# Routed experts of three batches: masked tiles against unmasked runs of 128 sorted rows, in two passes over the output's halves

## The chip, the cores and the metric

The kernel runs on one core of a Trainium2 chip. A core has TensorE (PE in the profile, with the loading of its stationary operand as PEld), VectorE (DVE), ScalarE (ACT), GpSimd (POOL) and SyncE (SP); matmuls read SBUF and write PSUM, which has eight banks of 512 f32 for each of 128 partitions. The metric is the device time of one execution in microseconds (us), as the median of several runs. Lower is better.

## The reference

The input x is [4, 256, 256]: four batches of 256 rows. Three parts follow one another, each on the normalised rows and added to x:

```python
x = x + attention(layernorm(x), wq, wk, wv, wo)     # 16 heads of 128, 4 key heads, 4 of 8 key chunks chosen for a row
x = x + cross_attention(ctx_512, ctx_512, masks, layernorm(x), Wq, bq, Wk, bk)
x = x + ffn(layernorm(x), weight, scale, expert_masks, router_w)

# ffn: each row goes to one of 32 experts
probs = softmax(einsum('bsd,ed->bse', x, router_w))
top1_w, top1_idx = max(probs), argmax(probs)
w_scaled = clip(round(weight / 0.5), -1, 1) * scale[:, None]
for e in range(32):
    y = einsum('bsi,oi->bso', x, w_scaled * expert_masks[e])
    out = where(top1_idx == e, y * top1_w, out)
```

An expert's weight is a ternary matrix of 256 x 256 times a mask of its own. There are 1,024 rows, so 32 to an expert on average.

## The kernel before

The attention goes through 32 steps: for each batch 8 steps (four key heads, two steps each with two heads). TensorE runs one step's scores while ACT, DVE and POOL work on the softmax of the step before and on the rotation of a later one. The steps are written out by hand for the first and the last batch and run in a loop for the two between; every engine has its own list of instructions, in which the order is that of the code, and waits for others by semaphores. The cross attention and the routing of a batch are done beside the attention of the next one; for the last batch they stand alone at the end.

The ffn is done on rows sorted by expert. The rows of the first three batches (768 rows, `NA` = 6 tiles of 128) are sorted in the last batch's steps: a one-hot of the expert, counts by triangular matmuls, a place for each row (`sort_places`), an indirect write of the rows to their places (`scatters`, POOL) and a read back in sorted order (`read_back`, SP). POOL normalises the sorted rows (`normalise_pair`, L401), TensorE transposes them (`transpose_sorted`, L1343), and ACT and DVE split them into a high and a low fp16 part (`sorted_hi` L559, `sorted_lo` L978).

Multiplying them goes by segments. A segment is a pair of a tile and an expert that has rows in it: 32 experts, and 5 more for the experts at the borders of tiles (`SEGS` = 37). For a segment DVE compares the experts of the tile's rows with the segment's (`sorted_masks`, L973, all 37 in a row) and multiplies the tile's four parts (high and low, two halves of the features) by that mask (`stage`, L587), into one of 22 buffers. To have the experts of sorted rows along the columns, DVE counts them (L946), TensorE spreads the counts (`sort_columns`, L1333) and ACT copies them (`expT`). TensorE then adds four matmuls with the masked tile as stationary and the expert's 256 outputs as moving operand to the tile's sums (`multiply`, L1365), which start from zero (L1356). Every sum is in row order at the end. Where in a tile and at which expert a segment stands is a number in `seg_i`, which an engine loads into its registers (`load_seg`, L262).

How far DVE stages and TensorE multiplies by which point of the last batch's routing is set by two tables, `STAGED_AT` and `MULTIPLIED_AT`: DVE's list has 2, 5, 9, 13 and 17 tiles before five such points, TensorE's 2, 9, 10, 14, 16 and 17 segments; the rest is done beside the last batch's experts.

The last batch (256 rows, 2 tiles) is sorted without going through memory, by a permutation as a matmul (L1400), and multiplied in another form (`last_segment`, L1422). There the expert's half of 128 outputs is the stationary operand and the moving one is a window of 256 columns of `last_x`, 128 sorted rows with their high and low parts side by side, from the expert's first row on. Nothing is masked: what an expert writes beyond its own rows the next expert writes over, and the tiles' columns have as much empty room behind them. An expert that begins in an earlier tile is done first at the tile's start (`edge`). The outcome is transposed, two columns to a row; DVE adds these (L1071), TensorE turns the sums (L1439), and `finish` (L1003, L587) applies the row's weight and adds it to x. POOL writes the rows to their places in the output (L427).

`ot_lo`, `times_cos` and others all go through one helper, so that L587 is in the profile the line of every plain two-operand instruction of DVE. L1191 is the attention's output, L1171 the transposes of probabilities, L1180 and L1181 their product with the values, L1088 and L1305 the last batch's transposes and routing logits, L630 its normalised rows, L821 its logits as DVE takes them.

## Time and profile before

| | |
|---|---|
| median of 3 runs | 344.36 us (343.11 to 344.75) |
| profiled execution | 345.17 us, span 342.7 us |
| PE, busy share of the span | 306.6 us (89%) |
| DVE | 232.5 us (68%) |
| ACT | 226.7 us (66%) |
| POOL | 189.5 us (55%) |
| chain that ended last | PE 54%, DVE 17%, ACT 14%, issue 10% |
| mean granted clock of TensorE | 0.971 |

The span runs from the first to the last instruction that the profile shows; the execution's own time has 2.5 us more. "Issue" is time in which an engine waited for nothing that the profile shows. A busy PE is not PE at its peak, since matmuls overlap and their ends are modelled: four matmuls that follow one another closely have a shorter distance from start to start than one of them takes. The clock granted to TensorE is 1.0 for 2.4 GHz and 0.5 for 1.2 GHz; a number between is a mean over a stretch.

### The profile page before, as it was taken

How to read it: one execution, taken by the hardware profiler on the slowest of the kernel's cores; microseconds unless marked ns; L12 is line 12 of the kernel's file. 1: busy time of each engine (PE TensorE's matmuls, PEld its weight loads, DVE VectorE, ACT ScalarE, POOL GpSimd, SP SyncE). 2: the span in 40 equal slices, each digit the busy share in tenths (PEclk: the TensorE clock that was granted, in tenths of full speed). 3: DMA queues.
4: the chain of work that ended last, by engine and by line, in shares of the span. 5: the costliest groups of instructions: out<-in, count | busy, mean ns of one | idle time of the engine just before them, and what ended most of it. 6: DMA issues, size and time to landing. Idle time of an engine off the chain costs nothing.

```text
span 342.7 us, 7209 instructions
## 1 busy us (share of the span) xinstructions
PE 306.6 (89%) x2183; PEld 267.4 (78%) x2184; DVE 232.5 (68%) x874; ACT 226.7 (66%) x618; POOL 189.5 (55%) x196
## 2 busy tenths in 40 slices
PE   8898899999999989999998999999599976688991
PEld 3576789889889978988888889888498866467880
DVE  3577667855457778667667885758768739898142
ACT  2778999797867887886888697868558664120000
POOL 6566575785647856636687465645526870112062
PEclk9999999999999999999999999999789999789996
DMA  8994024426000000000000000000001220002020
GB/s 239 377 381 92 2 44 81 75 54 123 0 2 0 4 0 2 1 0 0 0 0 0 0 0 2 0 3 2 0 2 47 77 69 0 3 0 65 2 92 31
DMA packets 6252, 16.01 MB, mean 47 GB/s; under 512 B 784, under 2 KB 3024, under 8 KB 6224
## 3 DMA queue, kind: packets, MB, share of 16 engines
q0 software_dynamic: 2192, 7.28, 9.0%
q1 hardware_dynamic: 3728, 7.90, 6.6%
q10 hardware_dynamic: 304, 0.49, 0.5%
q8 instruction: 14, 0.23, 0.3%
q14 instruction: 14, 0.11, 0.1%
HBM read 17.73 MB, written 2.13 MB: 58 GB/s over the span
## 4 chain that ended last, share of the span: by engine, by line
PE 54%; DVE 17%; ACT 14%; issue 10%; DMA 2%; DVEq 1%; POOL 1%; SPq 0%; ACTq 0%
PE banks L1145 9%; PE banks L1180 8%; PE banks L1162 6%; PE banks L1422 4%; ACT pp L495 4%; PE banks L1191 4%; PE banks L1181 4%; PE banks L1151 3%; PE banks L1160 3%; PE banks L1365 3%; PE banks L1171 3%; ACT qs L451 3%; DMA experts<-in_wq_dram 2%; PE banks L1138 2%; ACT oT_hi L444 2%
## 5 line engine op out<-in xcount | busy, mean ns | idle before, releaser
L322 POOL TENSOR_TENSOR qs<-qs,tab_sb 128x512 f32<-128x512 f32 (+1 forms) x48 | 54.1, 1126 | 44.4 <-ACT qs L451 44.4
L1180 PE MATMUL banks<-pp,values 128*128 128x256 f32 x128 | 41.5, 407 | 7.0 <-ACT pp L495 5.6
L325 POOL TENSOR_TENSOR qs<-qs 128x512 f32<-128x512 f32 x32 | 41.6, 1300 | 10.4 <-DVE qs L587 6.5
L450 ACT ACTIVATE qs<-banks 64x512 f32<-64x512 f32 (+1 forms) x48 | 25.2, 524 | 28.8 <-PE banks L1145 25.1
L1162 PE MATMUL banks<-kt,qs 128*128 128x264 f32 x128 | 42.5, 414 | 0.0
L1191 PE MATMUL banks<-w_hi,oT_hi 128*128 128x256 f32 x128 | 38.4, 300 | 2.5 <-DVE oT_lo L587 2.5
L382 POOL TENSOR_TENSOR experts<-experts,tern_h 128x512 f16<-128x512 f16 (+1 forms) x32 | 38.8, 1216 | 1.8 <-DVE tern_h L699 1.8
L1191 PE MATMUL banks<-w_hi,oT_lo 128*128 128x256 f32 x128 | 35.7, 279 | 0.0
L1191 PE MATMUL banks<-w_lo,oT_hi 128*128 128x256 f32 x128 | 35.7, 279 | 0.0
L587 DVE TENSOR_TENSOR oT_lo<-banks,oT_hi 128x512 fp32r<-128x512 f32 x32 | 22.1, 690 | 16.1 <-ACT oT_hi L444 16.1
L521 ACT ACTIVATE pp<-pp,small 128x256 f32<-128x256 f32 x64 | 32.2, 503 | 0.0
L502 ACT ACTIVATE pp<-banks,small 128x128 f32<-128x128 f32 x64 | 23.5, 368 | 12.5 <-DVE small L724 12.4
L504 ACT ACTIVATE pp<-banks,small 128x256 f32<-128x256 f32 x64 | 30.6, 479 | 0.0
L724 DVE CUSTOM_DVE_ANT_1 banks<-banks,small 128x256 f32<-128x256 f32 x64 | 26.1, 449 | 5.9 <-DVE small L720 5.9
L1180 PEld LDWEIGHTS banks<-pp,values 128*128 128x128 f32 x128 | 19.8, 194 | 11.5 <-ACT pp L495 8.4
L729 DVE RECIPROCAL small<-small 128x4 f32<-128x4 f32 x32 | 5.7, 177 | 33.9 <-ACT pp L504 33.8
L1145 PE MATMUL banks<-xnT_hi,w_hi 128*128 128x256 f32 x128 | 27.0, 293 | 1.6 <-DVE w_lo L616 0.8
L1160 PE MATMUL banks<-kt,qs 128*128 128x128 f32 x128 | 26.8, 291 | 1.8 <-issue 1.8
L1171 PE MATMUL banks<-con_all,pp 128*128 128x128 f32 x192 | 26.5, 274 | 2.0 <-ACT pp L521 1.9
L495 ACT ACTIVATE pp<-banks 128x768 f32<-128x768 f32 x31 | 25.2, 813 | 4.1 <-PE banks L1171 3.5
L1181 PEld LDWEIGHTS banks<-pp,values 128*128 128x128 f32 x128 | 24.9, 194 | 3.6
L1191 PEld LDWEIGHTS banks<-w_hi,oT_hi 128*128 128x128 f32 x128 | 24.2, 189 | 2.7 <-issue 2.7
(224 smaller groups left out, 871.0 us busy)
## 6 DMA issues: line engine op xcount, KB each, us to landing
experts<-in_masks_dram POOLq DMA_DIRECT2D x8, 512.0 KB, 6.6
experts<-in_wq_dram SPq DMA_DIRECT2D x4, 512.0 KB, 13.1
xscore<-scratch_rows SPq DMA_DIRECT2D x4, 264.0 KB, 4.0
experts<-in_wo_dram SPq DMA_DIRECT2D x2, 512.0 KB, 12.7
spill<-in_wo_dram SPq DMA_DIRECT2D x2, 512.0 KB, 12.0
rows<-in_x_dram SPq DMA_DIRECT2D x1, 768.0 KB, 13.7
experts<-in_wk_dram SPq DMA_DIRECT2D x1, 512.0 KB, 4.6
tab_sb<-in_tables_dram SPq DMA_DIRECT2D x1, 512.0 KB, 8.6
```

The costliest lines, as they stand in the source:

```text
L322: nc.gpsimd.tensor_tensor(sw, sw, (sin_sb if width == 1 else sinq_sb)[:, :].unsqueeze(1).to_broadcast([P, width, S]), ALU.mult).then_inc(s ...
L325: nc.gpsimd.tensor_tensor(dst, dst, sw, ALU.add).then_inc(rotation_done, 1)
L382: nc.gpsimd.tensor_tensor(e_ap, e_ap, tern_h[:, :], ALU.mult).then_inc(experts_ready, 1)
L495: nc.scalar.activation(pT[:, :, :], sc[:, 2 * qq:2 * qq + 2, 0:384], ACT.Copy).then_inc(probsT_ready, 1)
L521: last_i = nc.scalar.activation(probs[:, h, P:384], probs[:, h, P:384], ACT.Copy, scale=rsum[q][:, 2 + h:3 + h])
L1145: i = mm(proj[:, bk, h * S:(h + 1) * S], w(f"Q{g}", a)[:, kc * 512 + hh * D:kc * 512 + (hh + 1) * D], (xnT_hi if c == 0 else xnT_lo)[:, kc ...
L1160: mm(bk[:, 0:P], qt[:, q, h, 0:P], kt[:, g % 2, 0:P], start=True, stop=False)
L1162: mm(bk[:, P:P + S + NCH], qt[:, q, h, P:S], kt[:, g % 2, :], start=True, stop=False)
L1171: i = nc.tensor.transpose(sc[:, 2 * q + h, n * P:(n + 1) * P], probs[:, h, n * P:(n + 1) * P], id_sb[:, :])
L1180: mm(ot[:, h * S:(h + 1) * S], values[:, 0, g * D:(g + 1) * D], pT[:, h, 0:S], start=True, stop=False)
L1181: i = mm(ot[:, h * S + P:(h + 1) * S], values[:, 1, g * D:(g + 1) * D], pT[:, h, S:384], start=False, stop=True)
L1191: i = mm(y[:, t, :], (oT_hi, oT_lo)[a][:, h, t * P:(t + 1) * P], w(f"O{l // 2}", c)[:, hh * H:(hh + 1) * H], start=(l == 0 and h == 0 and ...
```

## The change

The first three batches' experts get the form that the last batch has. The sorted rows are kept as `sorted_tiles`: for each tile 128 rows with high and low part side by side and as many empty columns behind them, which POOL clears (`pads`, once, in the last batch's step 6). An expert takes 128 rows from its first row on, without a mask, into `wide_flat`, which is six banks of PSUM, one for each tile. Since six banks hold only half of the outputs, there are two passes (`sorted_times`, of which n below 37 is the first): outputs 0 to 127, and when DVE has read these (`sorted_sums`), 128 to 255. Two matmuls make a segment of a pass. `sorted_sums` adds high and low and leaves the sums transposed in SBUF; when both passes are done, twelve transposes turn them into rows in the three first banks, where `finish` takes them. The masks, the masked tiles, their buffers and tables, and the experts' columns with their matmuls, copies and counts go. The last batch's experts go by halves too, each with its own sums.

```diff
...
-HALVES = (4, 6)
-STAGED_AT = {"product": 2, "x1": 5, "exp": 9, "std": 13, "logits": 17, "perm": 17}
-MULTIPLIED_AT = {"product": 2, "rows": 9, "logits": 10, "counts": 14, "perm": 16, "starts": 17}
+HALVES = (6, 3)
+TIMES_AT = {"product": 2, "rows": SEGS, "logits": SEGS, "counts": SEGS + 6, "perm": SEGS + 10}
...
+        sortedT = early[:, :].bitcast(fp16).rearrange("p (k n) -> p k n", k=KC)
+        sorted_tiles = early[:, :].bitcast(fp16).rearrange("p (k t n x) -> p k t n x", k=KC, t=NA, x=2)
+        sorted_yT = [part.rearrange("p (i n) -> p i n", i=NA) for part in (tab_sb[:, :, :].rearrange("p a s -> p (a s)")[:, 0:NA * P],
+                                                                          values[:, :, :].rearrange("p a n -> p (a n)")[:, 0:NA * P])]
...
-        last_bank = (3, 4)
+        last_bank = (6, 7)
+        out_bank = (5, 6)
...
+                        pads = early[:, :].rearrange("p (b n) -> p b n", n=2 * P)[:, :, P:2 * P]
+                        nc.gpsimd.memset(pads, 0.0).then_inc(tl["cleared"], 1)
...
+                if m == 2:
+                    pool.wait_ge(scores_ready, B * STEPS)
...
-                        act.wait_ge(tl["expert_columns"], 1)
-                        nc.scalar.activation(expT[:, 0:4 * P], proj[:, 0], ACT.Copy)
-                        nc.scalar.activation(expT[:, 4 * P:NA * P], proj[:, 1, 0:(NA - 4) * P], ACT.Copy).then_inc(tl["expT"], 1)
...
-            def sorted_masks():
...
+                for t in range(2):
+                    i = nc.vector.scalar_tensor_tensor(sorted_tiles[:, :, 2 * m + t, 0:P, 1],
+                                                       banks[:, sort_bank[m], :].rearrange("p (k t n) -> p k t n", k=KC, t=2)[:, :, t, :], XN_UNIT,
+                                                       sorted_tiles[:, :, 2 * m + t, 0:P, 0], ALU.mult, ALU.subtract)
+                i.then_inc(tl["sortedT"], 1)
...
-            def stage(j):
...
+            def sorted_sums(o):
+
+                dve.wait_ge(tl["half_done"], o + 1)
+                for i in range(NA):
+                    r = nc.vector.tensor_reduce(sorted_yT[o][:, i, :], banks[:, i, :].rearrange("p (n x) -> p n x", x=2)[:, 0:P, :], AX.X, ALU.add)
+                r.then_inc(tl["half_read"], 1)
+
+            def last_sum(o, t):
+
+                half = banks[:, HALVES[o] + t, :].rearrange("p (n x) -> p n x", x=2)
+                nc.vector.tensor_reduce(last_yT[:, o, t, :], half[:, 0:P, :], AX.X, ALU.add).then_inc(lb["yT"], 1)
...
-            sorted_lo(0)
-            stages(1)
-            sorted_lo(1)
-            stages(STAGED_AT["product"])
+            for m in range(NA // 2):
+                sorted_lo(m)
             ot_lo(V - 1)
-            sorted_lo(2)
-            stages(STAGED_AT["x1"])
             post_dve(LAST, 1)
             post_dve(LAST, 2)
             post_dve(LAST, 3)
-            stages(STAGED_AT["exp"])
             post_dve(LAST, 4)
             second_stats(LAST)
-            stages(STAGED_AT["std"])
+            sorted_sums(0)
             post_dve(LAST, 5)
-            stages(STAGED_AT["logits"])
             centre_logits()
...
-            stages(SEGS)
+            sorted_sums(1)
             dve.wait_ge(lb["back"], 16)
             nc.vector.tensor_copy(tok_u[:, :], xscore[:, :, 258]).then_inc(tl["tokens"], 1)
+            dve.wait_ge(lb["half_done"], 1)
+            for t in range(TT):
+                last_sum(0, t)
             for i in range(NA):
+                dve.wait_ge(tl["y_in_bank"], i // 2 + 1)
                 finish(i, sums_flat[:, i * H:(i + 1) * H])
             dve.wait_ge(lb["half_done"], 2)
-            for s_ in range(TT):
-                for o in range(2):
-                    half = banks[:, HALVES[o] + s_, :].rearrange("p (n x) -> p n x", x=2)
-                    i = nc.vector.tensor_reduce(last_yT[:, o, s_, :], half[:, 0:P, :], AX.X, ALU.add)
-                i.then_inc(lb["yT"], 1)
+            for t in range(TT):
+                last_sum(1, t)
             for t in range(TT):
                 dve.wait_ge(lb["y_in_bank"], t + 1)
-                finish(NA + t, banks[:, last_bank[t], 0:H])
-
+                finish(NA + t, banks[:, out_bank[t], 0:H])
...
-                        sort_columns()
                         pe.wait_ge(tl["tables"], 1)
-                        out_at.extend(load_seg(mybir.EngineType.PE, 0, 0, E_N, (NA - 1) * H))
-                        extra_e.extend(load_seg(mybir.EngineType.PE, 2, 0, EXTRA, E_N - 1))
+                        sorted_at.extend(load_seg(mybir.EngineType.PE, 0, 0, E_N, WIDE - 2 * P))
+                        edge_at.extend(load_seg(mybir.EngineType.PE, 1, 0, EXTRA, E_N - 1))
...
-                    pe.wait_ge(tl["expT"], 1)
+                    pe.wait_ge(lb["rw_sum"], 1)
...
-            pe.wait_ge(tl["zeros"], 1)
-            pe.wait_ge(tl["sortedT"], 2)
-            for m in range(3):
-                mm(banks[:, m, :], id_bf[:, :], zeros_bf[:, :], start=True, stop=False, skip_group_check=True)
+            pe.wait_ge(tl["sortedT"], NA // 2)
+            pe.wait_ge(tl["cleared"], 1)
...
-            def multiply(j):
...
+            def window(flat, at):
+
+                return flat[:, at:at + 2 * P] if isinstance(at, int) else flat[:, bass.ds(at, 2 * P)]
+
+            def part_of(expert, kc, o):
+
+                if isinstance(expert, int):
+                    return experts[:, expert, kc, o * P:(o + 1) * P]
+                return experts[:, bass.ds(expert, 1), kc, o * P:(o + 1) * P].rearrange("p a n -> p (a n)")
+
+            def times(to, x_of, expert, at, o):
+
+                for kc in range(KC):
+                    i = mm(window(to, at), part_of(expert, kc, o), window(x_of[:, kc, :], at), start=(kc == 0), stop=(kc == KC - 1), skip_group_check=True)
+                return i
+
+            def sorted_times(n):
+
+                o, j = divmod(n, SEGS)
+                if n == SEGS:
+                    pe.wait_ge(tl["half_read"], 1)
+                    edge_at[:] = load_seg(mybir.EngineType.PE, 1, 0, EXTRA, E_N - 1)
+                if o == 1 and j >= EXTRA and (j - EXTRA) % 16 == 0:
+                    e = j - EXTRA
+                    sorted_at[e:e + 16] = load_seg(mybir.EngineType.PE, 0, e, e + 16, WIDE - 2 * P)
+                if j < EXTRA:
+                    i = times(wide_flat, sortedT, edge_at[j], 4 * P * (j + 1), o)
+                else:
+                    i = times(wide_flat, sortedT, j - EXTRA, sorted_at[j - EXTRA], o)
+                if j == SEGS - 1:
+                    i.then_inc(tl["half_done"], 1)
...
-            multiplies(MULTIPLIED_AT["product"])
+            until(TIMES_AT["product"])
             output(V - 1, 7)
-            multiplies(MULTIPLIED_AT["rows"])
+            until(TIMES_AT["rows"])
             pe.wait_ge(x2_ready, B)
             pe.wait_ge(oT_hi_ready, V)
             pe.wait_ge(oT_lo_ready, V)
             transposes(rows[:, NA:NT, :], ot).then_inc(x2T_in_bank, 1)
-            multiplies(MULTIPLIED_AT["logits"])
+            until(TIMES_AT["logits"])
...
+            until(TIMES_AT["counts"])
...
+            until(TIMES_AT["perm"])
...
+            until(2 * SEGS)
...
+            for o in range(2):
+                last_flat = banks[:, HALVES[o]:HALVES[o] + TT, :].rearrange("p b n -> p (b n)")
+                if o == 1:
+                    pe.wait_ge(tl["half_read"], 2)
+                    for i in range(NA):
+                        for a in range(2):
+                            t_ = nc.tensor.transpose(banks[:, i // 2, (i % 2) * H + a * P:(i % 2) * H + (a + 1) * P], sorted_yT[a][:, i, :], id_sb[:, :])
+                        if i % 2 == 1:
+                            t_.then_inc(tl["y_in_bank"], 1)
+                times(last_flat, last_x, edge, 4 * P, o)
+                for e in range(E_N):
+                    if e % 16 == 0:
+                        starts = load_last(e, e + 16, 6 * P)
+                    i = times(last_flat, last_x, e, starts[e % 16], o)
+                i.then_inc(lb["half_done"], 1)
+            for t in range(TT):
+                pe.wait_ge(lb["yT"], TT + t + 1)```

On POOL, in the last batch's steps 5 to 7 and behind them, before and then in the changed kernel (experts are the experts' masked weights, xnrow, spill and early or qs the normalised sorted rows):

```order
L325 TENSOR_TENSOR qs<-qs 128x512
L382 TENSOR_TENSOR experts<-experts,tern_h 128x512 x4
L401 ISA
L401 TENSOR_SCALAR xnrow<-xscore 128x256 x2
L401 TENSOR_SCALAR spill<-xscore 128x256 x2
L401 TENSOR_SCALAR early<-xscore 128x256 x2
```

```order
L321 TENSOR_TENSOR qs<-qs 128x512
L381 TENSOR_TENSOR experts<-experts,tern_h 128x512 x2
L378 MEMSET early 128x12x128
L381 TENSOR_TENSOR experts<-experts,tern_h 128x512 x2
L402 ISA
L402 TENSOR_SCALAR xnrow<-xscore 128x256 x2
L402 TENSOR_SCALAR spill<-xscore 128x256 x2
L402 TENSOR_SCALAR qs<-xscore 128x256 x2
```

A memset of 12 x 128 f32 now stands between the second and the third expert product, ahead of the three normalised pairs.

On DVE, in the last batch's routing, from its second statistics (L622 before, L619 now) to its logits (spill, tab_sb, values and pp are buffers of masked tiles before):

```order
L622 BN_STATS small<-rows 128x6 x2
L625 BN_AGGR small<-small 128x2 x2
L587 REGISTER_ALU
L587 TENSOR_TENSOR tab_sb<-qs,early 128x512
L587 REGISTER_ALU
L587 TENSOR_TENSOR values<-qs,early 128x512
...
L630 TENSOR_SCALAR last_y<-rows,small 128x256 x2
L587 REGISTER_ALU
L587 TENSOR_TENSOR values<-qs,early 128x512
...
L821 SCALAR_TENSOR_TENSOR small<-small,banks 128x32 x2
```

```order
L619 BN_STATS small<-rows 128x6 x2
L622 BN_AGGR small<-small 128x2 x2
L962 TENSOR_REDUCE tab_sb<-banks 128x128 x6
L627 TENSOR_SCALAR last_y<-rows,small 128x256 x2
L810 SCALAR_TENSOR_TENSOR small<-small,banks 128x32 x2
```

Four masked tiles ahead of the normalised rows and four behind them are gone; ahead of the normalised rows stand the six sums of the first pass.

On PE, around the last batch's transposes (L1088 before, L1044 now) and logits (L1305, now L1260):

```order
L1365 ISA
L1365 MATMUL banks<-experts,tab_sb 128x256 x4
L1088 MATMUL banks<-con_all,rows 128x128 x4
L1365 ISA
L1365 MATMUL banks<-experts,tab_sb 128x256 x4
L1305 MATMUL banks<-ffn_sb,post 128x32 x4
L1365 ISA
L1365 MATMUL banks<-experts,values 128x256 x4
```

```order
L1317 ISA
L1317 MATMUL banks<-early,experts 128x256
L1044 MATMUL banks<-con_all,rows 128x128 x4
L1260 MATMUL banks<-ffn_sb,post 128x32 x4
L262 TENSOR_LOAD seg_i
L1317 ISA
L1317 MATMUL banks<-early,experts 128x256
```

All 37 segments of the first pass now stand ahead of the transposes, where 9 of 37 stood; the second pass begins behind the logits with a load of registers, and each matmul has an address instruction (ISA) of its own, where a segment of four had one or two.

## Rows read from the trace of the kernel before

**Rows 1.** The chain that ended last: start us, us, what.
```profile
323.99 9.63 PE banks L1422 x88
333.64 1.42 DVE last_yT L1071 x4
```

**Rows 2.** TensorE in time: start, us, operation, out<-in, count, [idle before <-releaser].
```profile
275.87 0.46 PE L1160 MATMUL banks<-kt,qs 128*128 128x128 f32 x2 [1.75 <-issue]
...
281.01 0.60 PE L1343 MATMUL banks<-con_all,xnrow 128*128 128x128 f32 x4
...
283.68 0.88 PE L1171 MATMUL banks<-con_all,pp 128*128 128x128 f32 x6 [1.20 <-ACT pp L521]
...
289.15 0.59 PE L1356 MATMUL banks<-zeros_bf,id_bf 128*128 128x512 bf16 x2 [1.91 <-DVE qs L978]
...
290.37 0.37 PE L1191 MATMUL banks<-w_hi,oT_hi 128*128 128x256 f32 x1
...
296.59 1.03 PE L1365 MATMUL banks<-experts,spill 128*128 128x256 f16 x4 [3.28 <-DVE spill L587]
297.42 2.77 PE L1365 MATMUL banks<-experts,tab_sb 128*128 128x256 f16 x12
...
301.73 1.41 PE L1305 MATMUL banks<-ffn_sb,post 128*128 128x32 f32 x8
...
307.54 1.05 PE L1400 MATMUL banks<-perm,last_rows 128*128 128x256 f16 x8 [1.08 <-DVE perm L1049]
309.84 0.61 PE L1365 MATMUL banks<-experts,pp 128*128 128x256 f16 x4 [1.25 <-DVE pp L587]
...
323.82 9.78 PE L1422 MATMUL banks<-last_x,experts 128*128 x88
```

**Rows 3.** DVE in time, from the masks to the last batch's places.
```profile
283.71 3.35 DVE L973 TENSOR_SCALAR early<-expT 128x128 f16 x32
286.98 0.68 DVE L978 SCALAR_TENSOR_TENSOR qs<-banks,qs 128x512 f16<-128x512 f32 x1
...
292.03 0.69 DVE L587 TENSOR_TENSOR rows<-rows,banks 128x512 f32<-128x512 f32 x1 [0.58 <-PE banks L1191]
...
297.99 0.88 DVE L884 SCALAR_TENSOR_TENSOR rows<-post,small,rows 128x256 f32<-128x256 f32 x2
...
299.91 0.25 DVE L625 BATCH_NORM_AGGREGATE small<-small 128x2 f32<-128x6 f32 x2
...
301.39 0.73 DVE L630 TENSOR_SCALAR last_y<-rows,small 128x256 f32<-128x256 f32 x2
...
303.39 0.40 DVE L821 SCALAR_TENSOR_TENSOR small<-small,banks 128x32 f32<-128x32 f32 x2
...
305.18 0.68 DVE L1040 SCALAR_TENSOR_TENSOR last_rows<-last_y,last_rows 128x512 f16<-128x512 f32 x1
```

**Rows 4.** ACT in time, around the last step's probabilities and product.
```profile
283.11 0.52 ACT L521 ACTIVATE pp<-pp,small 128x256 f32<-128x256 f32 x1
...
287.27 0.60 ACT L444 ACTIVATE oT_hi<-banks 128x512 fp32r<-128x512 f32 x1 [0.89 <-PE banks L1181]
```

**Rows 5.** POOL in time: the last expert products and the first normalised pair.
```profile
273.19 4.49 POOL L382 TENSOR_TENSOR experts<-experts,tern_h 128x512 f16<-128x512 f16 x4
277.76 1.09 POOL L401 TENSOR_SCALAR xnrow<-xscore 128x256 f32<-128x256 f32 x2
```

**Rows 6.** The line of POOL's memset: durations ns min/median/max, start us, shapes.
```profile
L328 POOL MEMSET last_x<- x1: 1832/1832/1832, 2.0 to 2.0; 128x2048 f16 x1
```

**Rows 7.** Lines of register loads on TensorE's queue, in the same form.
```profile
L1407 PEldq TENSOR_LOAD <-last_i x3: 312/1107/1111, 308.2 to 324.5; - x3
L262 PEldq TENSOR_LOAD <-seg_i x2: 610/1476/2341, 272.7 to 275.1; - x2
```

**Rows 8.** Two slices: engines' busy us (count), granted clock, DMA share, GB/s.
```profile
295.00:296.00 1.00, 0.00 (x0) 0.00 (x0) 0.84 (x5) 0.00 (x0) 0.50 (x1) 0.81 0.00 0
302.00:303.00 1.00, 1.00 (x9) 1.00 (x10) 1.00 (x4) 0.63 (x1) 0.00 (x0) 0.78 0.00 0
```

More of the change, by code:

```diff
@@ L742, in body @@
                         sort_places()
-                    if last and l == AT_TABLES:
-                        sort_row_experts()
                     if last and l == AT_LOGITS:
@@ L801, in body @@
                         nc.vector.memset(ones_f, -1.0).then_inc(lb["ones"], 1)
-                    if last and l == 7:
-                        sorted_masks()
             POST_N = 7
@@ L959, in sort_tables @@
                 tc(nc.vector.tensor_reduce(tile_f[:, 1:E_N], tile_c, AX.X, ALU.add))
[L960 to L973 removed]
+                tc(nc.vector.scalar_tensor_tensor(tile_f[:, 1:E_N], tile_f[:, 1:E_N], float(P), ends[:, 0:E_N - 1], ALU.mult, ALU.add))
```

125 lines of the change are left out of this document (23 added, 102 removed).

## The prediction

> **What bounds the kernel now.** I read the chain of work that ended last from its end, then TensorE's instructions in order of time over the last 75 us, and beside them those of DVE, ACT and POOL. In [rows 1] the reader is to see that the chain's last long piece is TensorE itself: 9.63 us of L1422, then four sums on DVE (1.42 us) and the way out. In [rows 2] the engine runs from 309.84 without a gap until 323.82 + 9.78 = 333.6. Between 289.15 and 309.84 it is not the bound: it stands idle 1.91 us ahead of L1356, 3.28 ahead of 296.59, 1.08 ahead of L1400 and 1.25 ahead of 309.84, and three of these four end on DVE's preparing of masked tiles (L978, L587 twice), one on the permutation's columns. So up to 309.84 DVE sets the time, and after it the matmuls that DVE kept back: 54 groups of four (21 sorted segments and 33 of the last batch), 216 matmuls in 23.76 us, 0.110 us each. [rows 3] shows DVE's share: 32 of the 37 masks in a row for 3.35 us, and tiles masked with them up to the logits at 303.39.
>
> **The change part by part.** Times are of the profiled execution, 345.17 us with a span of 342.7; the median of the runs is 344.36, 0.81 lower. I call a change under 0.5% (1.7 us) "the same", about the least that a measurement of this kernel can tell from none.
>
> *To the last transposes of probabilities.* The twelve column matmuls go, and the two register loads (2.34 and 0.61 us, [rows 7]) stand directly behind the product before them. POOL ends its last rotation as its expert products begin at 273.19 [rows 5], so the next scores can start some 2.3 us ahead of 275.87 [rows 2], and the probabilities, ready at 283.11 + 0.52 = 283.63 [rows 4], at 281.3. But ahead of their transposes TensorE has those of the sorted rows, and these wait for POOL, whose three pairs of L401 (from 277.76, 1.09 each) ended at 281.0. POOL's queue now has the clearing of the pads among its expert products: 1,536 f32 elements. The one memset of the trace, 2,048 f16, took 1.83 us [rows 6]: 1.37 us by element, 2.75 by byte, and nothing if it found POOL idle. I take 1.37, as POOL's other work goes by element: an f16 product of 512 takes 4.49 / 4 = 1.12 us, an f32 row of 256 takes 0.55 [rows 5], 2.2 and 2.1 ns for an element. The Trainium skill (VectorE: DVE Perf Modes, "Zero memsets can be issued as uint32 (trn2)") has a memset take one cycle per element whatever its type, though of VectorE; no run here shows it for GpSimd, and the sum is the one above by that rule and 1.4 us longer by bytes. The third pair is then ready at 282.4, its four transposes (0.60) end at 283.0, and L1171 starts there, 0.7 us ahead of 283.68. Bounds: 0.6 us later (by byte), 2.2 us earlier (nothing).
>
> *From there to the last x1.* Before, 8.35 us lie between 283.68 and the addition at 292.03 [rows 2, 3]: the masks end at 287.06, then come two subtractions and a masked tile, the zero matmuls and two segments. Now the product is there 3.59 us after L1171's start, as ACT's copy at 287.27 shows [rows 4]; the copy takes 0.60, a subtraction like that at 292.03 takes 0.69, the output's matmuls 1.66 (290.37 to 292.03): with semaphores 6.6 us. The subtractions of the sorted rows (three of 0.68, now six halves of 0.34 to 0.68) run meanwhile, as ACT is through with the third copy 0.89 us ahead of 287.27. At 0.34 they cost nothing, at 0.68 they hold the last one up by 0.7; I take nothing, since DVE's other sizes go by element. The x1 addition comes at 282.95 + 6.6 = 289.55, 2.5 us early.
>
> *From x1 to the logits.* The masked tiles between x1 and the statistics lay beside ACT's exponentials, so I count no gain there. x2 is ready at 298.87 - 2.5 = 296.4, its statistics at 300.16 - 2.5 = 297.65 [rows 3]. TensorE's first pass has 70 matmuls behind the output: 7.8 us at the pace of the 88 in 9.78, so it ends at 297.3 if the clock holds. Six sums follow on DVE at 1.42 / 4 = 0.355 each [rows 1], 2.1 us, until 299.8. They stand ahead of the normalised rows (L630) and cover the 1.2 us between 300.16 and 301.39, but cost 0.9 more: L630 comes 1.55 us early instead of 2.5. The logits come 2.9 us early, at 300.5, as before they were taken at 303.39 behind four more masked tiles. TensorE has them by 297.3 + 0.6 for the transposes + 0.7 for ACT's copy + 1.4 (L1305 as slow as at 301.73) = 300.0.
>
> *To the permuted rows.* Behind the six sums TensorE loads five registers (0.61) and then 16 (1.11), with ten matmuls between (1.1). With half of the second load exposed the six segments end at 302.3 and the counts at 302.6, while DVE ends L1040 (305.18 and 0.68 more) at 303.0: hidden by 0.4, and lost by 0.2 if all of it is exposed. The permuting matmuls start at 307.54 - 2.9 = 304.65 and end at 305.7.
>
> *The run to the end.* Before, 2.30 us pass from 307.54 to the run, of which 1.25 is a wait for a masked tile. Now 27 segments of two matmuls and twice 66 of the last batch follow at once: 186 x 0.110 = 20.5 us, and twelve transposes at 0.11 to 0.15 (four in 0.60) = 1.3 to 1.8, of which I take 1.3, the pace of a long run. DVE's copies of last_x, its second six sums and the first half of the last batch's lie beside these, each with some 5 us to spare. Five loads of 16 registers and one of one stand in this run. All exposed they cost 5.9 us; the one of before, at 324.5 [rows 7], lies inside the 88 matmuls and cost nothing, so I take nothing. The end is at 327.5 instead of 333.6, 6.1 us early. Behind it lie two sums instead of four, one of them on the path: 0.35 more.
>
> ACT's copies of the columns and DVE's extra table count as nothing: both stood ahead of waits for other engines. Sum: 345.17 - 6.45 = 338.7, and 0.81 less against the median of the runs: **338 us**.
>
> **The rivals.**
> *The clock falls at the wait for POOL.* TensorE's product ahead of 281.01 moves up by some 2 us, so it has nothing from about 279.0 to 280.3 and then only three groups of four transposes until 283. After the 3.28 us without work ahead of 296.59 the granted clock is at half; it fell within the slice at 295 and rose within that at 302 [rows 8], some 6.8 us, in which a matmul took 0.23 us (twelve from 297.42, 2.77). For: the new stretch is as long, with little work in it. Against: 1.91 us of idle ahead of 289.15 cost nothing. If half the clock lasts 3.4 to 6.8 us there, the 5.2 us of matmuls from L1171 to the output grow by 1.7 to 3.4: 339.7 to 341.4. The Trainium skill (TensorE: Matmul & The Clock Gate, "Why this matters for your kernels") also has idle gaps between bursts bring the lower clock.
> *The register loads are exposed.* If the sequencer gains no lead after the wait for the permutation, up to 5.9 us come back: 343.9, no difference that can be told. Against it stands the load at 324.5, which cost nothing. The Trainium skill (Runtime: NRT & Kernel Launch, "Instruction fetch mechanics") gives about 200 ns per register, an estimated 16 us for the run's loads; the trace does not agree, with 1.11 us for sixteen [rows 7].
> *Slower than before: the first pass at half clock, in front of x2.* All 35 segments stand ahead of the last batch's transposes on TensorE, and the sums on them stand ahead of L630 on DVE. At 0.23 us the 70 matmuls take 16.1 us instead of 7.8. With the pieces ahead at half clock too (3.4) the loss is 11.5 us, and the time 349. It decides from 6.5 us of loss on, when the clock stays low for some 13 us of busy TensorE; the fall of before was over after 6.8. For it: nothing else of the chain can pass the late pass. Against it: the pass is unbroken work, and in such work the clock came back before.
> *The change doesn't do what it says*: the matmuls of the new form take longer than 0.110, through an address register for each or windows that cross banks. L1422 has both already, at that pace; I keep little for it, at 342 to 347.
>
> **How the numbers follow.** The sum as worked: 0.52, with a range of its own of 336.4 to 340.5 (the clearing at nothing or by byte; the six subtractions and twelve transposes at their upper bounds). The clock at POOL's wait: 0.27, 340.5. Loads exposed in part or wholly: 0.09, 341 to 344. The first pass at half clock: 0.05. The new form slower: 0.07. The range goes from 335.8, a little below the low bound as a quieter DVE may speed POOL, to 342.2, which takes in the clock's rival and half of the loads. Faster means under 342.6: 0.52 + 0.27 + 0.05 of the loads + 0.03 of the form = 0.87. The same, to 346.1: 0.07. Slower: 0.06.
>
> **What would show it.** The profile after should have no TensorE gap over 0.5 us behind the permuting matmuls, and some 22 us from there to the end of its last long run; POOL's memset near 1.4 us and L1171's last start 0.7 us early; the first pass ending within 1 us of the statistics; counts that DVE doesn't wait for. The prediction is wrong if the granted clock is low between 283 and 297, if gaps of about 1.1 us stand at the register loads, or if x1 is not some 2.5 us early.

## The result, and the profile after

The changed kernel took 349.87 us (median of four runs, 348.82 to 352.10) against 343.74 for the kernel before on the same chip: ratio 1.0171, 95% interval 1.0118 to 1.0224. Timed again later, 349.21 against 344.76, ratio 1.0151 (1.0107 to 1.0195). The prediction was 338.0 us, 335.8 to 342.2, with 0.87 on faster. It was wrong by 11.9 us and in sign.

The profiled execution took 352.1 us, its span 350.3. TensorE from the last probabilities' transposes on (start us, us, engine, line, operation, out<-in, count, [idle before <-releaser]), to be laid beside [rows 2]:

```profile
285.63 0.87 PE L1127 MATMUL banks<-con_all,pp 128*128 128x128 f32 x6 [0.76 <-ACT pp L522]
...
292.14 8.53 PE L1317 MATMUL banks<-early,experts 128*128 128x256 f16 x70
...
303.60 1.46 PE L1317 MATMUL banks<-early,experts 128*128 128x256 f16 x10 [0.68 <-issue]
306.09 0.61 PE L1317 MATMUL banks<-early,experts 128*128 x2 [1.02 <-issue]
...
308.56 1.25 PE L1365 MATMUL banks<-perm,last_rows 128*128 128x256 f16 x8
309.64 2.57 PE L1317 MATMUL banks<-early,experts 128*128 x22
312.98 4.47 PE L1317 MATMUL banks<-early,experts 128*128 x32 [0.77 <-issue]
317.76 0.41 PE L1317 MATMUL banks<-last_x,experts 128*128 128x256 f16 x2 [0.31 <-issue]
319.20 4.75 PE L1317 MATMUL banks<-last_x,experts 128*128 x32 [1.04 <-issue]
324.98 4.66 PE L1317 MATMUL banks<-last_x,experts 128*128 x32 [1.03 <-issue]
...
330.79 4.94 PE L1317 MATMUL banks<-last_x,experts 128*128 128x256 f16 x34
336.89 4.66 PE L1317 MATMUL banks<-last_x,experts 128*128 x32 [1.17 <-issue]
342.07 0.77 PE L1398 MATMUL banks<-con_all,last_yT 128*128 128x128 f32 x4 [0.52 <-DVE last_yT L968]
```

Two things stand here that [rows 2] does not have. The waits between the runs end on "issue", that is on nothing of another engine; and 32 matmuls take 4.66 us, where the 88 of before took 9.78. A matmul's record lasts 0.28 us, so in a run of 32 the starts lie (4.66 - 0.28) / 31 = 0.141 us apart; before, (9.78 - 0.27) / 87 = 0.109. The clock is not the reason: from 309.0 to the end of the last run it was granted in full. From the permutation to the end of the last run it is 308.56 to 341.55 = 33.0 us; before, 307.54 to 333.6 = 26.1.

The lines themselves (durations ns min/median/max, first and last start, shapes) tell what the engine's queue holds beside matmuls, first the line of before, then two of after, the second its loads in the last batch:

```profile
L1422 PEldq FUSED_REGOPS  x100: 46/46/74, 310.0 to 332.2; - x100
```
```profile
L1317 PEldq FUSED_REGOPS  x280: 46/46/79, 289.5 to 341.2; - x140
```
```profile
L1372 PEldq TENSOR_LOAD <-last_i x5: 306/1104/1240, 317.2 to 335.5; - x5
```

FUSED_REGOPS is the address instruction (ISA in the order): it works out the places that the next matmuls read and write. Before there were 100 for the 132 matmuls of L1422, three for each group of four, because a group's two row addresses and two bank addresses serve two matmuls each. Now there are 280 for 280.

DVE, around the last batch's logits, to be laid beside [rows 3]:

```profile
300.71 2.08 DVE L962 TENSOR_REDUCE tab_sb<-banks 128x128 f32<-128x256 f32 x6 [0.24 <-PE banks L1317]
302.71 0.73 DVE L627 TENSOR_SCALAR last_y<-rows,small 128x256 f32<-128x256 f32 x2
303.35 0.40 DVE L810 SCALAR_TENSOR_TENSOR small<-small,banks 128x32 f32<-128x32 f32 x2
```

The six sums take the 2.1 us that were foreseen, but the logits come at 303.35, as before at 303.39, and not at 300.5. That lateness is older than the sums, and belongs to this execution: in the second profiled execution of the same kernel (349.24 us) the same places read

```profile
282.63 0.82 PE L1127 MATMUL banks<-con_all,pp 128*128 128x128 f32 x6
...
289.10 8.53 PE L1317 MATMUL banks<-early,experts 128*128 128x256 f16 x70
...
300.30 0.40 DVE L810 SCALAR_TENSOR_TENSOR small<-small,banks 128x32 f32<-128x32 f32 x2
...
305.69 1.89 PE L1365 MATMUL banks<-perm,last_rows 128*128 128x256 f16 x8
...
334.04 4.65 PE L1317 MATMUL banks<-last_x,experts 128*128 x32 [1.23 <-issue]
```

with the transposes 1.05 us earlier than in [rows 2] (0.7 were foreseen), the logits at 300.30, and still 33.0 us from the permutation to the end of the last run.

### The profile page after: what moved, and what is told of

It is laid out like the page before. It is cut to its first block, busy times and chain, and to the rows that moved or that the text cites. A ratio compares the mean times of both kernels' runs of the same rounds, so it can differ in the third digit from the quotient of the medians.

```text
span 350.3 us, 7217 instructions
## 1 busy us (share of the span) xinstructions
PE 313.0 (89%) x2181; PEld 266.9 (76%) x2181; DVE 221.9 (63%) x813; ACT 226.3 (65%) x616; POOL 190.4 (54%) x197
## 4 chain that ended last, share of the span: by engine, by line
PE 57%; ACT 15%; DVE 14%; issue 10%; DMA 2%; POOL 1%; DVEq 0%; SPq 0%; ACTq 0%
PE banks L1317 10%; PE banks L1101 8%; PE banks L1136 8%; PE banks L1118 6%; PE banks L1147 4%; ACT pp L496 4%; PE banks L1137 4%; PE banks L1107 3%; PE banks L1116 3%; PE banks L1127 3%; ACT qs L452 2%; DMA experts<-in_wq_dram 2%; ACT oT_hi L445 2%; PE banks L1094 2%; DVE xnrow L627 1%
## 5 line engine op out<-in xcount | busy, mean ns | idle before, releaser
L318 POOL TENSOR_TENSOR qs<-qs,tab_sb 128x512 f32<-128x512 f32 (+1 forms) x48 | 54.0, 1125 | 45.9 <-ACT qs L452 45.9
L321 POOL TENSOR_TENSOR qs<-qs 128x512 f32<-128x512 f32 x32 | 42.0, 1314 | 10.4 <-DVE qs L584 6.5
L1118 PE MATMUL banks<-kt,qs 128*128 128x264 f32 x128 | 43.4, 422 | 0.0
L381 POOL TENSOR_TENSOR experts<-experts,tern_h 128x512 f16<-128x512 f16 (+1 forms) x32 | 38.9, 1218 | 1.8 <-DVE tern_h L696 1.8
L522 ACT ACTIVATE pp<-pp,small 128x256 f32<-128x256 f32 x64 | 32.2, 502 | 0.0
L1127 PE MATMUL banks<-con_all,pp 128*128 128x128 f32 x192 | 26.6, 274 | 3.9 <-ACT pp L522 3.9
```

What stands on the lines that cost most here:

```text
L318: nc.gpsimd.tensor_tensor(sw, sw, (sin_sb if width == 1 else sinq_sb)[:, :].unsqueeze(1).to_broadcast([P, width, S]), ALU.mult).then_inc(s ...
L321: nc.gpsimd.tensor_tensor(dst, dst, sw, ALU.add).then_inc(rotation_done, 1)
L381: nc.gpsimd.tensor_tensor(e_ap, e_ap, tern_h[:, :], ALU.mult).then_inc(experts_ready, 1)
L1118: mm(bk[:, P:P + S + NCH], qt[:, q, h, P:S], kt[:, g % 2, :], start=True, stop=False)
L1127: i = nc.tensor.transpose(sc[:, 2 * q + h, n * P:(n + 1) * P], probs[:, h, n * P:(n + 1) * P], id_sb[:, :])
```

## Experiments

Two theories. **A:** TensorE's sequencer is the bound. An address instruction in front of nearly each matmul takes it longer than the matmul takes the array, so no matmuls gather in the queue, and a register load, which the sequencer also has to do, stops the array for its whole length. **B:** the banks. Half by half, each group writes into a window that overlaps the one just written, in the same bank, where the kernel before went to and fro between two pairs of banks.

**Fixed windows.** Nearly all the address instructions go, the overlap and the loads stay.

```diff
-  i = times(wide_flat, sortedT, j - EXTRA, sorted_at[j - EXTRA], o)
+  i = times(wide_flat, sortedT, j - EXTRA, sorted_at[j - EXTRA] if (j - EXTRA) % 16 == 0 else fixed(j - EXTRA, 24), o)
-  i = times(last_flat, last_x, e, starts[e % 16], o)
+  i = times(last_flat, last_x, e, starts[0] if e % 16 == 0 else fixed(e, 8), o)
```

> The changed kernel with 30 of every 32 experts' windows at fixed places (every 24th row, or every 8th of the last batch, so that neighbouring windows overlap as they do with real counts); the loads of 16 addresses all stay, and the first window behind each load still uses one. Sums over rows are therefore not the reference's. Theory A (TensorE's sequencer: the address instruction in front of nearly every matmul takes longer than the matmul): without it the matmuls come every 0.109 us as in the kernel before instead of 0.141, 186 x 0.032 = 6.0 us less, and the six loads of some 1.1 us are issued ahead behind queued matmuls, another 4 to 5 us less: 338 to 340.5 us, ratio 0.984 to 0.991 to the kernel before. Theory B (the banks: each group writes into a window that overlaps the one just written, in one bank, where the kernel before went to and fro between two pairs of banks): nothing changes, pace 0.14, 349 to 350 us.

Measured: 340.02 us, ratio 0.9869 (0.9810 to 0.9929), some 9.9 us under the changed kernel (11.0 when both were timed again beside one another, below). 40 of the 280 address instructions are left, and its sums over rows are not the reference's. Its TensorE:

```profile
309.16 6.06 PE L1317 MATMUL banks<-early,experts 128*128 128x256 f16 x54
...
315.05 7.37 PE L1317 MATMUL banks<-last_x,experts 128*128 128x256 f16 x66
...
323.57 7.37 PE L1317 MATMUL banks<-last_x,experts 128*128 128x256 f16 x66
```

66 matmuls in 7.37 us, 0.109 each, and no idle before a run, though the same loads of 1.10 us stand among them. The windows overlap as before. B falls, A holds. (The windows also begin at round places here; that this is not what counts is shown by the version with one address instruction per pair, below, which keeps the real ones.)

**The order of halves alone, in the kernel before.**

```diff
+  for o in range(2):
+      for e in range(16, E_N):
+          last_segment(starts[e % 16], ..., e == E_N - 1, (o,))
```

> The kernel before, with one thing of the change: the last 16 experts of the last batch go half by half (16 experts' first halves, then 16 experts' second halves) and not expert by expert. In the first of these passes each matmul has an address instruction of its own, in the second each pair shares one, since the addresses of the rows are kept in registers; the overlap of windows in a bank is the same in both. Theory A: first pass at 0.136 to 0.145 us per matmul (32 matmuls in 4.4 to 4.6 us, less what a lead covers), second at 0.109 (3.5 us); in all about 1 us slower than the kernel before. Theory B: both passes at about 0.14, 2 us slower.

Measured: 344.42 us, ratio 1.0025 (0.9989 to 1.0062): no difference that can be told, where A expected 1 us and B 2, and the interval reaches from 0.4 us less to 2.1 us more. So the rows have to decide. The last 88 matmuls took 10.15 us instead of 9.78. By the microsecond (PE busy, its matmuls, granted clock, DMA):

```profile
327.00:328.00 1.00, 1.00 (x11) 1.00 0.20 70
328.00:329.00 1.00, 1.00 (x9) 1.00 0.18 62
329.00:330.00 1.00, 1.00 (x10) 1.00 0.37 131
330.00:331.00 1.00, 1.00 (x12) 1.00 0.38 131
```

The counts include matmuls begun before. In the slices at 328 and 329 the pace drops, and at 330 it is back: the slow stretch is the end of the pass of first halves, and the pass of second halves, where a pair of matmuls shares one address instruction, runs at full pace. The overlap is the same in both, so this too speaks against B. A had the pace right and named the lead, but took nothing off for it: the matmuls queued ahead covered the first part of the slow pass. The step to carry is that a lead, of which the load just ahead had used a part, hides a slow sequencer for some twenty matmuls, not for 186.

**Addresses ahead of both matmuls.** The same sums, the three addresses of a pair in one place.

```diff
+  if not isinstance(at, int):
+      for ap in (window(to, at), window(x_of[:, 0, :], at), window(x_of[:, 1, :], at)):
+          nc.tensor.lower_ap(ap)
```

> The changed kernel, with the three addresses of an expert (bank window, rows of the first and of the second 128 columns) worked out ahead of its two matmuls: 7 register operations that stand as one packed address instruction of six and one single register operation, then two matmuls, where the changed kernel has two packed ones, one ahead of each matmul. Theory A: if the single one is cheap (30 to 50 ns), a pair takes the sequencer 0.2 us, less than the 0.218 us of its matmuls, and the pace returns to 0.109: 6 us less, 344 us, with the loads still in view at 0.6 to 1.0 us each; if it costs as much as a packed one, nothing is gained, 350 us. Theory B: 350 us, pace 0.14.

Measured: 346.82 us, ratio 1.0080 (1.0053 to 1.0107), between the two answers. The addresses of a pair became one packed instruction and a remainder, and the remainder differs (the whole execution, then the microsecond from 294 to 295):

```profile
L1318 PEldq FUSED_REGOPS  x192: 42/74/83, 288.1 to 335.8; - x192
L1318 PEldq ALU_OP  x64: 32/32/36, 288.3 to 313.2; - x64
```
```profile
L1318 PEldq ALU_OP  x5: 32/32/32, 294.0 to 295.0; - x5
L1318 PEldq FUSED_REGOPS  x4: 74/74/74, 294.1 to 294.9; - x4
```

In the two passes over the three batches it is one operation with a record of 32 ns, and the first pass takes 7.98 us instead of 8.53. Its mean of 0.112 a matmul is not a pace, though: 59 of the 69 distances are the array's 0.109, under a lead, and the last ten are 0.126 in the mean. The second fence shows why: the single operations stand 0.245 us apart, more than the 0.218 of a pair in the array. So the single operation is not cheap; from its start to the next packed one's it is 0.113 us, and 0.132 from the packed one to it. In the last batch the remainder is a second packed instruction, and 32 matmuls take 4.29 to 4.41, 0.130 to 0.133 a matmul, with 1.03 to 1.14 us of idle at the loads as before. Once the lead is used up, the pace follows the address instructions.

**One address instruction per pair.** As above, with the rows' two column halves in tiles of their own:

```diff
-  sortedT = early[:, :].bitcast(fp16).rearrange("p (k n) -> p k n", k=KC)
+  sortedT = [early[:, :].bitcast(fp16)[:, 0:WIDE], spill[:, :].bitcast(fp16)[:, 0:WIDE]]
```

> As the one before, and the rows' two halves of columns lie in tiles of their own, so that the three addresses take 5 or 6 register operations, one packed instruction per pair of matmuls (ACT copies each pair of sorted tiles in two instructions and GpSimd clears in two). Theory A: a pair takes the sequencer about 0.078 + 0.078 + 0.01 = 0.165 us against 0.218 us of TensorE: pace 0.109, and a lead of 0.05 us per pair that hides half of each load: 6.0 + 2 to 4 us less, 340 to 342 us, ratio 0.988 to 0.995 to the kernel before. Theory B: 350 us, pace 0.14.

Measured: 341.66 us, ratio 0.9918 (0.9879 to 0.9956). The last batch's 128 matmuls, grouped (busy us, mean ns of one | idle before them), of the changed kernel and then of this one:

```profile
L1317 PE MATMUL banks<-last_x,experts 128*128 x128 | 18.8, 280 | 3.3 <-issue 3.2
```
```profile
L1325 PE MATMUL banks<-last_x,experts 128*128 x128 | 14.5, 272 | 0.2 <-issue 0.2
```

4.3 us of pace and 3.1 us of idle come back together, though the loads are all there. Not half of each load is hidden, as expected, but nearly all: two matmuls take 0.218 us, and the address instructions of this version start 0.152 us apart, so the sequencer gains faster than I had it (0.165).

**The loads twice.** In the changed kernel, and in the version with fixed windows, each of the last batch's four loads of 16 starts is done twice. The two versions were timed again beside them.

```diff
   starts = load_last(e, e + 16, 6 * P)
+  again = load_last(e, e + 16, 6 * P)
```

> The changed kernel once more, as the measure for the next one: 349 to 350 us, ratio 1.014 to 1.018; its five loads between the second pass and the end each with 0.7 to 1.1 us of idle TensorE behind it.

> The changed kernel with each of the last batch's four loads of 16 starts done twice (even experts use the one, odd experts the other), nothing else. Theory A (TensorE's sequencer has no lead, so a load's whole 1.10 us is on the path): 4 x 1.1 = 4.4 us more than the changed kernel, 353.5 to 354.3. Rival (the idle beside a load is the wait for a bank or for VectorE, and the load only lies in it): at most 1 us more.

> The version with fixed windows once more, as the measure for the next one: 339 to 341 us, the loads without idle TensorE behind them.

> The version with fixed windows (the same part of the sums left out), with the last batch's four loads done twice. Theory A (with few address instructions the sequencer runs ahead, and loads are issued while matmuls stand in the queue): as far as the queue holds 2.2 us of matmuls, 20 of them, nothing is added; if it holds but 1.1 us, half of it is seen: 0 to 2.4 us more than with single loads. Rival (a load always stops TensorE): 4.4 us more.

Measured: the changed kernel 349.21 us and with the loads twice 354.93 (1.0304, 1.0271 to 1.0337): 5.7 us more, 4.4 expected and at most 1 by the rival. With fixed windows 338.19 (0.9844, 0.9807 to 0.9882; 339 to 341 was expected) and 341.64 (0.9935, 0.9908 to 0.9962): 3.4 us more, against at most 2.4 by A and 4.4 by its rival, so here too the rows decide. The idle of both with loads twice, the changed form first:

```profile
317.26 5.44 PE L1317 MATMUL banks<-last_x,experts 128*128 x32 [2.20 <-issue]
324.33 4.59 PE L1317 MATMUL banks<-last_x,experts 128*128 x32 [1.62 <-issue]
...
331.40 4.76 PE L1317 MATMUL banks<-last_x,experts 128*128 x32 [0.94 <-issue]
338.75 5.09 PE L1317 MATMUL banks<-last_x,experts 128*128 x32 [2.59 <-issue]
```
```profile
313.21 3.74 PE L1317 MATMUL banks<-last_x,experts 128*128 x32 [0.85 <-issue]
317.30 3.73 PE L1317 MATMUL banks<-last_x,experts 128*128 x32 [0.35 <-issue]
322.97 3.73 PE L1317 MATMUL banks<-last_x,experts 128*128 x32 [0.41 <-issue]
327.45 3.73 PE L1317 MATMUL banks<-last_x,experts 128*128 x32 [0.75 <-issue]
```

Two loads take 2.2 us (2.6 at the last place). In the version with fixed windows 0.35 to 0.85 of it is seen, so 1.35 to 1.85 us of queued matmuls, 12 to 17 of them, lie in front (13 to 17 matmuls start while the two loads last): a load does not always stop TensorE. In the changed kernel 2.20 and 2.59 are seen; 0.94 at the place behind the twelve transposes, which need no addresses; and 1.62 behind the run of 5.44 us, which went in part at half clock (317.8 to 321.2), so that its matmuls queued. With single loads the four places had 1.04, 1.03, 0 and 1.23 (0.7 to 1.1 at each was expected). The idle is thus 4.05 us more, and the runs of 5.44 and 5.09 are 0.7 and 0.4 longer by half clock, 5.15 in all, against 5.17 us between the two profiled executions.

With fixed windows the idle rows sum to 2.4 us, but from the last batch's first matmul to the end of its last run the profiled executions differ by 3.3 us (19.2 against 15.9). Idle is counted from the end of a record of 0.273 us, which in an unbroken run overlaps the next one by 0.164: four stops cost 0.66 us more than their idle, which makes 3.0 of the 3.3. A's bound left this out; its mechanism stands.

**A table operation that stood still.** In the first profiled execution DVE and, below it, POOL read:

```profile
270.10 0.22 DVE L942 SCALAR_TENSOR_TENSOR small<-small,spill 128x31 f32<-128x31 f32 x1
270.36 2.00 DVE L943 TENSOR_SCALAR seg_i<-small 128x32 int32<-128x32 f32 x1
...
273.06 1.24 DVE L837 TENSOR_SCALAR bias_x<-bias_x 128x512 bf16<-128x512 bf16 x1
```
```profile
270.04 0.96 POOL L393 DMA_INDIRECT scratch_rows<-rows,slot_u  x1 [0.30 <-issue]
271.03 1.29 POOL L318 TENSOR_TENSOR qs<-qs,tab_sb 128x512 f32<-128x512 f32 x1
```

A doubling of 32 numbers lasted 2.00 us, until POOL's rotation was over (271.03 + 1.29 = 272.32); in the second execution the same instruction took 0.18. The Trainium skill (SBUF — State Buffer, "Who interferes with whom") has VectorE's tensor_scalar able to take a port pair that GpSimd shares, which whoever comes second waits for; the trace agrees in part: the 2.00 us end within 0.05 us of POOL's rotation, but they cover two of POOL's instructions, the rest of the scatter and the rotation.

```diff
-  nc.vector.tensor_scalar(seg_i[:, 0, :], tile_f, 2.0, None, ALU.mult)
+  nc.vector.scalar_tensor_tensor(seg_i[:, 0, :], tile_f, 1.0, tile_f, ALU.mult, ALU.add)
```

> The changed kernel with one VectorE instruction in another form: the doubling of the 32 starts, a TENSOR_SCALAR that took 2.00 us in the profiled execution (270.36 to 272.36, until GpSimd's rotation of 271.03 to 272.31 was over), becomes a SCALAR_TENSOR_TENSOR (x times 1 plus x), whose like just ahead of it took 0.22 us beside GpSimd's work. Theory P (the TENSOR_SCALAR form stood still until GpSimd let it in, and was 2 us late only in those executions where it met GpSimd): the instruction takes 0.2 us in every execution, the slow ones of the changed kernel (350.8 and 352.1) go, the median falls by about 1 us to 348.5 to 349, highest 350. Rival (the spread comes of the clock's low stretches alone): median 349.5 to 350.5 with 352 still among the times. The address instructions are as in the changed kernel, so both expect it 1.2% or more above the kernel before.

> The version with one packed address instruction per pair of matmuls, and the table's instruction in the form that does not meet GpSimd. That version's times lay in two groups, about 339.7 and 341.9. Theory P: the upper group goes, median 339.5 to 340 us, ratio about 0.987. Rival: both groups stay, median 341 to 342.

Measured: the changed kernel with the other form 349.23 us, ratio 1.0142 (1.0110 to 1.0175), all six runs within 348.94 to 349.44; its median is that of the changed kernel timed again, between the two answers. On one instruction per pair 340.60 (0.9897, 0.9854 to 0.9939), and the two groups stayed (339.47 to 339.81, 341.39 to 342.80), as the rival had it and not theory P. In that version's profile the table operation took 0.26 beside POOL's scatter, but the next TENSOR_SCALAR waited:

```profile
269.60 1.50 DVE L842 TENSOR_SCALAR bias_x<-bias_x 128x512 bf16<-128x512 bf16 x1
```
```profile
269.64 1.30 POOL L318 TENSOR_TENSOR qs<-qs,tab_sb 128x512 f32<-128x512 f32 x1
```

So that this form can stand still beside POOL's work is shown in the rows. It does not always: in the second execution of the changed kernel the same bias_x instruction began at 269.47, 0.6 us into a scatter, took 0.29 us, and the scatter 1.40 instead of 0.96. That it makes the spread of the times is not shown, since the place of the low-clock stretch changes from one execution to the next too.

**The best version: loads early, permutation later.** On top of the last one, the loads that open the second pass stand right behind the first, and then the permutation goes 13 pairs into the second pass instead of 10.

```diff
   until(TIMES_AT["rows"])
+  edge_at[:] = load_seg(mybir.EngineType.PE, 1, 0, EXTRA, E_N - 1)
+  sorted_at[0:16] = load_seg(mybir.EngineType.PE, 0, 0, 16, WIDE - 2 * P)
-  "perm": SEGS + 10}
+  "perm": SEGS + 13}
```

> As the one before, and the two loads that open the second pass (5 and 16 addresses, 0.6 and 1.1 us) are issued right behind the first pass, ahead of the waits for the last batch's normalised rows, logits and the first half's sums, where TensorE's queue still holds matmuls. In the version with one address instruction per pair TensorE stood idle for 1.1 and 0.4 us beside them, and the counts came 1.4 us after their one-hot. Theory A: 1.0 to 1.4 us less than the version before this one: 338.3 to 339.0 us. Rival (the path through sums and permutation hides the loads): no change, 339.5 to 340.

> As the one before, with 13 pairs instead of 10 of the second pass in front of the last batch's permutation, so that TensorE has work while VectorE makes the permutation (in the version with one address instruction per pair it waited some 0.9 us there). If that wait is on the path, 0.3 to 0.6 us less; if the permutation's result is what comes late, the same or up to 0.3 us more.

Measured: 340.45 us (0.9879, 0.9840 to 0.9918) with the loads early, no gain that can be told from the 340.60 before it, where A expected 1.0 to 1.4: the counts then waited for DVE's one-hot, and TensorE 1.05 us for the permutation. With the permutation later that wait is 0.39 and the time 338.72 us, ratio 0.9839 (0.9800 to 0.9877). That is 1.7 us less where 0.3 to 0.6 was expected, but the intervals of these two overlap, and the last one's profiled execution had no half clock from 251.0 to 332.9, while the other's had it from 283.5 to 286.9. That the last one beats the kernel before by 1.6% they leave no doubt of.

## Why the prediction was wrong

Its steps against the first profiled execution (352.1 us; forecast 338.7 for one like that of before). Rows with a place in the span are cumulative, rows with a length are not; 3.9 + 10.15 - 0.65 = 13.4:

| step | forecast | measured | difference |
|---|---|---|---|
| last transposes of probabilities start | 282.95 | 285.63 (282.63 in the second) | +2.7 |
| from there to the x1 addition | 6.6 | 6.7 | +0.1 |
| first pass, 70 matmuls | 7.8 | 8.53 | +0.7 |
| logits taken on DVE | 300.5 | 303.35 (300.30 in the second) | +2.85 |
| permuting matmuls start | 304.65 | 308.56 | +3.9 |
| permutation to end of the last run | 22.85 | 33.0 | +10.15 |
| tail | 11.2 | 10.55 | -0.65 |

**The step that failed is "186 x 0.110 = 20.5".** The pace was read off L1422, with the remark that it "has both already", address registers and windows. It had the registers, but three address instructions for four matmuls, and these were enough ahead: in the trace of before they take 0.396 us per group of four matmuls (starts), against 0.436 of the array. One per matmul takes 0.124 and 0.148 us by turns, against 0.109, and a longer distance now and then, which these runs do not explain, brings the mean to 0.141. That is 186 matmuls at some 0.141, 5.8 us, and 0.7 in the first pass, whose first 41 distances are still 0.109 under a lead; only 0.2 of the 0.7 held DVE up (0.24 of idle ahead of the sums). The Trainium skill (TensorE: Matmul & The Clock Gate, "Wait — 56ns, not 53.3ns?") gives the array's share, columns at 2.4 GHz and about 2.5 ns, an estimated 109 ns for 256 columns; the versions without the address bound agree at 0.109, and the changed kernel's 0.141 is not the array's.

**"So I take nothing" for the loads failed with it.** The reason was the load at 324.5 that cost nothing [rows 7]; it stood in a queue with a lead. The same line of [rows 7] held a case against it:

```profile
L1407 PEldq TENSOR_LOAD <-last_i x2: 312/710/1107, 308.2 to 308.6; - x2
```
```profile
309.24 0.41 DVE L587 TENSOR_TENSOR pp<-qs,early 128x512 f16<-128x512 f16 x1
```

The second of these loads ends at 309.7, and TensorE's 1.25 us of idle end at 309.84. The prediction read them as a wait for a masked tile alone, as the row names DVE; that tile was ready at 309.65, so the load by itself would have held TensorE as long. In the changed kernel the loads from the permutation on were seen at 0.77, 0.31, 1.04, 1.03 and 1.17 us, 4.3 of the 5.9 us bounded. These are the gaps that the prediction had named as a sign of being wrong. The one in front of whose matmuls the twelve transposes stand cost nothing, as these need no addresses. The loads at the opening of the second pass held the counts up by about 1 us, where 0.2 was the bound; some 0.2 of it is half clock (the pair ahead of the counts took 0.61 us instead of 0.38).

Each of these was a rival with a small chance (0.07 and 0.09), and each was priced as if alone. They have one cause, and come together. In the second execution, which was not late at the logits, the steps add up: 338.7 - 0.2 to the logits, + 1.25 from there to the permutation, + 10.15 from there to the end of the last run, - 0.65 in the tail = 349.25, measured 349.24. The 10.15 are 5.9 of pace, 3.6 of loads and 0.65 of half clock at the permutation there, and 5.8 and 4.3 in the first execution. The chances should have been joined, and one count of the order's ISA rows against the matmuls, 280 for 280 against 100 for 132, would have given the cause more than 0.16.

**Right by the runs:** POOL's clearing (1.38 us, 1.37 taken by element), its place in front of the last transposes and their start (282.63 in the second execution, 282.95 forecast; in the first they waited for ACT), the six subtractions at nothing, the six sums at 2.08, twelve transposes at 0.11. The logits (300.30 against 300.5) are in part luck: the transposes were 0.3 us early and the first pass 0.7 longer than forecast.

**The early 2.7 us of the first execution** were not the change's: the second does not have them. Laid beside it, DVE is 1.3 us late behind a stretch of low clock that lasted longer (to 254.4 instead of 250.6), 1.8 ahead of the table operation, 3.6 behind its 2.00 us and 4.5 behind the next TENSOR_SCALAR (1.24 us instead of 0.29); 3.0 reach the transposes. In the slice

```profile
252.00:253.00 1.00, 1.00 (x5) 0.61 (x4) 0.85 (x11) 0.07 (x1) 0.00 (x0) 0.50 0.08 16
```

the changed kernel's clock is at half, where that of the kernel before was at full.

**The clock's rival.** That the clock would fall at the wait for POOL did not happen in these two executions: it was at full from 254.4 (250.6 in the second) until after the logits. It did in the profiled execution of the changed kernel with the other form of the table operation: at half from 281.2 to 284.6, and from the last transposes to x1 it was 8.25 us instead of 6.7, 1.6 more, about the rival's lower price. In the two executions it fell where the prediction had no term for it, in front of the permutation, from 305.6 to 309.0 and from 301.8 to 308.6:

```profile
307.00:308.00 1.00, 1.00 (x7) 0.73 (x5) 0.86 (x5) 0.00 (x0) 0.00 (x0) 0.50 0.09 16
```

In the second the permuting matmuls took 1.89 us instead of 1.05; but the load at 308.8 cost nothing there, where the first shows 0.77, since matmuls at half clock (0.23 us each) are slower than their address instructions (0.141 in the mean) and queue.

## What to carry to other kernels

Order loops so that one address serves several matmuls, and bring a pair's addresses into one instruction (here 8 us). When two small rivals have one cause, give them one chance and the sum of their prices.

## What the runs showed of the hardware

- TensorE's sequencer works on a packed address instruction for 0.124 to 0.152 us by the distance of their starts, though its record lasts 46 to 74 ns; a single register operation (record 32 ns) still takes 0.113. The matmuls add almost nothing to this: packed instructions of 74 ns start 0.152 us apart with two matmuls between them, and 0.153 with one.
- The sequencer runs ahead of the array by 12 to 17 of these matmuls (1.35 to 1.85 us) and no more: one load of 1.10 us is hidden by that, two in a row are not.
- A TENSOR_SCALAR of 32 columns on DVE took 2.00 us instead of 0.18 when POOL had begun its scatter 0.32 us earlier, while a SCALAR_TENSOR_TENSOR beside the same scatter took 0.22. Another TENSOR_SCALAR, 0.6 us into a scatter, took its usual 0.29, and the scatter 1.40 instead of 0.96.
